# GpSimd norms the rows itself in a two-layer decoder kernel, and VectorE keeps the sums and the statistics

## The diff under test

The two instructions of each norm, and for the two outer norms the multiplication by the row of weights and the addition of the row, are issued on GpSimd, right behind its power, instead of on VectorE. VectorE keeps the additions out of PSUM, the statistics and the small products of the expert block's norm. The lengths in the build-time order are also set anew: the power from 1.03 to 0.72, the norm from 0.62 on VectorE to 0.8 on GpSimd, the rows of the outer norms 2.3 on GpSimd, sums with statistics from 1.25 to 1.45, and some others. The order of steps follows from these lengths.

```diff
@@ -71,7 +71,7 @@
 
     def normed(h, tag, ln, after, us, name=None):
 
-        return chain(h, (tag, h), after, ("dve", 0.62), ("pe", 0.25, ("one", "T", ln, h)), ("act", us))
+        return chain(h, (tag, h), after, ("pool", 0.8), ("pe", 0.3, ("one", "T", ln, h)), ("act", us))
 
     both = range(HALVES)
 
@@ -79,36 +79,37 @@
         part(h, ("in_stats", h), "dve", 1.2)
         if h == 0:
             part(h, "ctx_stats", "dve", 0.7)
-        at = part(h, ("in_stats", h), "pool", 1.03, (("in_stats", h), "dve"))
+        at = part(h, ("in_stats", h), "pool", 0.72, (("in_stats", h), "dve"))
         if h == 0:
             part(h, "ctx_stats", "pool", 0.5, ("ctx_stats", "dve"))
         at = normed(h, "in_norm", LN_IN, at, 0.4)
         if h == 0:
             chain(h, "ctx_norm", ("ctx_stats", "pool"), ("dve", 0.2), ("pe", 0.15, ("one", "CT")), ("act", 0.5))
-        part(h, ("ungated", h), "pool", 0.7, (("in_norm", h), "dve"))
+        part(h, ("ungated", h), "pool", 0.7, (("in_norm", h), "pool"))
         part(h, ("shift", h), "pe", 0.5, (("in_norm", 1 - h), "act"), opens=[(("one", "shift", h), (("shift", h), "dve"))])
-        part(h, ("shift", h), "dve", 1.25, (("shift", h), "pe"), (("ungated", h), "pool"))
-        at = part(h, ("shift", h), "pool", 1.03, (("shift", h), "dve"))
-        part(h, ("mix_norm", h), "dve", 0.62, at)
-        part(h, ("mix_norm", h), "pe", 0.25, (("mix_norm", h), "dve"), opens=[(("one", "T", LN_SHIFT, h), (("mix_norm", h), "act"))])
-        at = part(h, ("mix_norm", h), "act", 0.48, (("mix_norm", h), "pe"), (("shift", 1 - h), "pe"))
+        part(h, ("shift", h), "dve", 1.45, (("shift", h), "pe"), (("ungated", h), "pool"))
+        at = part(h, ("shift", h), "pool", 0.72, (("shift", h), "dve"))
+        part(h, ("mix_norm", h), "pool", 0.8, at)
+        part(h, ("mix_norm", h), "pe", 0.25, (("mix_norm", h), "pool"), opens=[(("one", "T", LN_SHIFT, h), (("mix_norm", h), "act"))])
+        at = part(h, ("mix_norm", h), "act", 0.57, (("mix_norm", h), "pe"), (("shift", 1 - h), "pe"))
         part(h, ("mix_kv", h), "pe", 0.9, at, opens=[(("one", "kv", h), (("mix_scan", h), "dve"))])
-        part(h, ("mix_kv", h), "act", 0.85, (("mix_kv", h), "pe"))
+        part(h, ("mix_kv", h), "act", 1.2, (("mix_kv", h), "pe"))
         part(h, ("mix_scan", h), "dve", 1.2, (("mix_kv", h), "act"), *([(("mix_scan", 0), "dve")] if h else []))
-        at = chain(h, ("mixed", h), (("mix_scan", h), "dve"), ("pe", 0.5, ("one", "mixed", h)), ("dve", 1.3), ("pool", 1.03))
-        at = chain(h, ("ln1_norm", h), at, ("dve", 2.2), ("pool", 1.03))
-        at = normed(h, "a1_norm", LN_A1, at, 0.95)
-        part(h, ("y_a1", h), "pool", 0.7, (("a1_norm", h), "dve"))
-        part(h, ("y_b1", h), "pool", 0.7, (("a1_norm", h), "dve"))
+        at = chain(h, ("mixed", h), (("mix_scan", h), "dve"), ("pe", 0.5, ("one", "mixed", h)), ("dve", 1.45), ("pool", 0.72))
+        at = chain(h, ("ln1_rows", h), at, ("pool", 2.3))
+        at = chain(h, ("ln1_norm", h), at, ("dve", 0.95), ("pool", 0.72))
+        at = normed(h, "a1_norm", LN_A1, at, 1.03)
+        part(h, ("y_a1", h), "pool", 0.7, (("a1_norm", h), "pool"))
+        part(h, ("y_b1", h), "pool", 0.7, (("a1_norm", h), "pool"))
 
     def attention_out(t, h, at, mlp):
-        at = chain(h, (t + "_out", h), at, ("pe", 1.8, ("one", "out_" + t, h)), ("dve", 1.25), ("pool", 1.03))
+        at = chain(h, (t + "_out", h), at, ("pe", 1.8, ("one", "out_" + t, h)), ("dve", 1.45), ("pool", 0.72))
         if not mlp:
             return at
-        at = normed(h, t + "_h_norm", LN_A1H if t == "a1" else LN_A2H, at, 0.48)
-        part(h, (t + "_y", h), "pool", 0.7, ((t + "_h_norm", h), "dve"))
+        at = normed(h, t + "_h_norm", LN_A1H if t == "a1" else LN_A2H, at, 0.57)
+        part(h, (t + "_y", h), "pool", 0.7, ((t + "_h_norm", h), "pool"))
         at = quarters(h, t + "_hid", at, "act", 0.85, "hid_" + t)
-        at = chain(h, (t + "_mlp", h), at, ("pe", 1.8, ("one", "mlp_" + t, h)), ("dve", 1.25), ("pool", 1.03))
+        at = chain(h, (t + "_mlp", h), at, ("pe", 1.8, ("one", "mlp_" + t, h)), ("dve", 1.45), ("pool", 0.72))
         return at
 
     def cross(t, h, at):
...
@@ -132,28 +133,30 @@
 
     def middle(h):
         at = attention_out("a1", h, (("a1", "o", A1_STEPS - 1), "dve"), True)
-        at = chain(h, ("ln2_norm", h), at, ("dve", 2.2), ("pool", 1.03))
-        at = normed(h, "a2_norm", LN_A2, at, 0.48)
-        part(h, ("y_a2", h), "pool", 0.7, (("a2_norm", h), "dve"))
-        part(h, ("y_b2", h), "pool", 1.4, (("a2_norm", h), "dve"))
+        at = chain(h, ("ln2_rows", h), at, ("pool", 2.3))
+        at = chain(h, ("ln2_norm", h), at, ("dve", 0.95), ("pool", 0.72))
...
         at = cross("xa", h, at)
         at = attention_out("xa", h, at, False)
-        part(h, ("moe_norm", h), "dve", 1.0, at)
-        part(h, ("moe_rnorm", h), "pool", 1.03, (("moe_norm", h), "dve"))
-        at = chain(h, ("moe_norm", h), (("moe_norm", h), "dve"), ("pe", 0.25, ("one", "T", LN_MOE, h)), ("act", 0.4))
+        part(h, ("moe_norm", h), "pool", 0.8, at)
+        part(h, ("moe_norm", h), "dve", 0.45, at)
+        part(h, ("moe_rnorm", h), "pool", 0.72, (("moe_norm", h), "dve"))
+        at = chain(h, ("moe_norm", h), (("moe_norm", h), "pool"), ("pe", 0.25, ("one", "T", LN_MOE, h)), ("act", 0.4))
         part(h, ("moe_route", h), "pe", 0.35, at, opens=[(("one", "route", h), (("moe_top", h), "dve"))])
         for j in range(2):
             part(h, ("moe_hid", h, j), "pe", 0.88, at, opens=[(("one", "hid_moe", h, j), (("moe_hid", h, j), "act"))])
@@ -242,7 +245,7 @@
                 part("m", ("gla", "c", s - 1, n), "dve", 1.25, (("gla", "u", s - 1), "dve"))
                 part("m", ("gla", "q", s - 1, n), "pool", 1.3, (("gla", "c", s - 1, n), "dve"))
     at = chain("m", "gla_sum", (("gla", "g", G_PAIRS - 1), "pe"), ("act", 1.1))
-    at = chain("m", "gla_rms", at, ("pe", 0.9, ("one", "GM")), ("act", 3.9), ("dve", 1.5))
+    at = chain("m", "gla_rms", at, ("pe", 0.9, ("one", "GM")), ("act", 3.9), ("dve", 2.8))
     part("m", "keys_xa", "pool", 2.3, ("gla_rms", "dve"))
     for h in both:
         rear(h)
@@ -1545,20 +1548,6 @@
                         V.tensor_scalar(spread, mean_var[:, :, 1], 1.0 + EPS, EPS * EPS, ALU.mult, ALU.add).then_inc(*by("var", ln, h))
                     else:
                         V.tensor_scalar(spread, mean_var[:, :, 1], EPS, None, ALU.add).then_inc(*by("var", ln, h))
-
-                def norm(ln, src):
-                    dve.wait_ge(*at("rstd", ln, h))
-                    for n in range(2):
-                        ins = V.tensor_scalar(normed[:, n, :], src[:, n, :], mean_var[:, n, 0:1], rstd[b][h][:, n:n + 1], ALU.subtract, ALU.mult)
-                    ins.then_inc(*by("normed", ln, h))
-
-                def affine_rows(ln, g_row, b_row):
-
-                    dve.wait_ge(*at("normed", ln, h))
-                    V.tensor_tensor(y_n, normed, bc(g_row, 2), ALU.mult).then_inc(*step())
-                    dve.wait_ge(*stepped())
-                    V.tensor_tensor(y_n, y_n, bc(b_row, 2), ALU.add).then_inc(*step())
-                    dve.wait_ge(*stepped())
 
                 def add_out(dst, other, *key):
 
@@ -1633,44 +1618,32 @@
                 add_out(x_n, x_in_h[b][h], "mixed", h)
                 stats(LN_LN1, x_n)
                 yield "mixed", h
-                norm(LN_LN1, x_n)
-                affine_rows(LN_LN1, row["ln1_g"], row["ln1_b"])
+                dve.wait_ge(*at("rows", LN_LN1, h))
                 stats(LN_A1, y_n)
                 yield "ln1_norm", h
-                norm(LN_A1, y_n)
-                yield "a1_norm", h
 
                 need("w_a1")
                 dve.wait_ge(*at("y_row", "a1", h))
                 add_out(work, more, "out_a1", h)
                 stats(LN_A1H, work)
                 yield "a1_out", h
-                norm(LN_A1H, work)
-                yield "a1_h_norm", h
                 dve.wait_ge(*at("y_sum", "a1", h))
                 add_out(work, more, "mlp_a1", h)
                 stats(LN_LN2, work)
                 yield "a1_mlp", h
                 need("w_a2")
-                norm(LN_LN2, work)
-                affine_rows(LN_LN2, row["ln2_g"], row["ln2_b"])
+                dve.wait_ge(*at("rows", LN_LN2, h))
                 stats(LN_A2, y_n)
                 yield "ln2_norm", h
-                norm(LN_A2, y_n)
-                yield "a2_norm", h
...
@@ -1836,6 +1806,20 @@
                 def ln(n):
                     pool.wait_ge(*at("var", n, h))
                     power(rstd[b][h], var_eps[b][h], "rstd", n, h)
+
+                def norm(n, src):
+                    pool.wait_ge(*at("rstd", n, h))
+                    for k in range(2):
+                        ins = G.tensor_scalar(normed[:, k, :], src[:, k, :], mean_var[:, k, 0:1], rstd[b][h][:, k:k + 1], ALU.subtract, ALU.mult)
+                    ins.then_inc(*by("normed", n, h))
+
```

(67 more changed lines are left out.)

## The program it belongs to

```python
x = x + L0_attn(layernorm(x))      # token shift, norm, a scan over time
x = x + L0_xattn(layernorm(x), ctx)  # ln1, self-attention + MLP, ln2, cross attention + MLP
x = x + L0_ffn(layernorm(x))       # quantized MLP
x = x + L1_attn(layernorm(x))      # gated linear attention, a scan over time
x = x + L1_xattn(layernorm(x), ctx, ctx)
x = x + L1_ffn(layernorm(x))       # 8 experts, top 2

def _ln(x, g, b):                  # in L0_xattn, for ln1, ln2 and the inner norms
    m = jnp.mean(x, -1, keepdims=True)
    v = jnp.var(x, -1, keepdims=True)
    return (x - m) * jax.lax.rsqrt(v + 1e-05) * g + b
```

## Baseline

| | before |
|---|---|
| time, median of 2 runs | 1067.6 us (1066.01 to 1069.19) |
| the profiled execution: own time, span | 1062.94 us, 1061.2 us |
| TensorE busy (PE) | 883.1 us, 83% |
| VectorE busy (DVE) | 721.2 us, 68% |
| ScalarE busy (ACT) | 605.6 us, 57% |
| GpSimd busy (POOL) | 436.9 us, 41% |
| chain that ended last, by engine | PE 54%, DVE 21%, ACT 14%, issue 6%, POOL 3% |
| VectorE's norm (L1552) in that chain | 2% |
| mean granted clock of TensorE | 0.91 of full speed |

### Its profile

The page is one execution under the profiler, slowest core; times in us unless marked ns, Lnnn a source line. Parts: engine busy times, 40 slices in busy tenths (PEclk is TensorE's granted clock), DMA queues, the critical chain, the costliest instruction groups (busy, mean ns, idle before and its releaser), DMA issues.

```text
span 1061.2 us, 17169 instructions
## 1 busy us (share of the span) xinstructions
PE 883.1 (83%) x6266; PEld 585.0 (55%) x6266; DVE 721.2 (68%) x1704; ACT 605.6 (57%) x1228; POOL 436.9 (41%) x457
## 2 busy tenths in 40 slices
PE   1759887999889778788995888899888887878987
PEld 0524454556668533566773345465666763256866
DVE  3756876787875468786547488778887556878622
ACT  1434885986666461465533388688766747145632
POOL 4333555556443106534122255665644321553400
PEclk9968998999999889999867799999999998889966
DMA  6510000000000000000000000000000000000000
GB/s 110 110 29 0 2 2 1 2 1 1 2 2 1 1 0 0 1 2 2 6 15 0 1 1 2 2 1 2 1 1 1 2 1 1 0 1 1 2 1 20
DMA packets 33645, 8.69 MB, mean 8 GB/s; under 512 B 23555, under 2 KB 33179, under 8 KB 33563
## 3 DMA queue, kind: packets, MB, share of 16 engines
q1 hardware_dynamic: 27840, 7.23, 3.3%
q10 hardware_dynamic: 5723, 0.37, 0.4%
HBM read 6.55 MB, written 1.05 MB: 7 GB/s over the span
## 4 chain that ended last, share of the span: by engine, by line
PE 54%; DVE 21%; ACT 14%; issue 6%; POOL 3%; DMA 1%; SPq 1%; DVEq 0%; ACTq 0%
PE psum L837 7%; PE psum L825 6%; PE psum L699 6%; PE psum L856 5%; PE psum L707 5%; ACT room_p L1163 5%; PE psum L863 4%; PE psum L684 3%; PE psum L880 3%; PE psum L997 3%; DVE nmax L1409 2%; DVE scratch L1552 2%; DVE wide_k L1506 2%; POOL room_p L1797 2%; PE psum L989 2%
## 5 line engine op out<-in xcount | busy, mean ns | idle before, releaser
L1797 POOL TENSOR_TENSOR room_p<-room_p,rrec 128x1024 f32<-128x1024 f32 (+3 forms) x128 | 159.1, 1254 | 142.4 <-DVE rrec L1413 141.6
L1163 ACT ACTIVATE room_p<-psum,nmax 128x512 f32<-128x512 f32 x256 | 172.9, 696 | 26.6 <-DVE nmax L1409 26.4
L1409 DVE TENSOR_REDUCE nmax<-psum 128x2 f32<-128x1024 f32 x128 | 154.0, 1209 | 21.8 <-PE psum L699 21.6
L1834 POOL TENSOR_TENSOR rstd<-var_eps,minus_half 128x2 f32<-128x2 f32 x96 | 67.4, 702 | 213.9 <-DVE var_eps L1547 198.0
L699 PE MATMUL psum<-wide_k,wide_q 32*128 32x512 f32 x512 | 114.8, 657 | 24.7 <-ACT room_p L1163 20.2
L1852 POOL TENSOR_TENSOR scratch<-scratch,sm 128x616 f32<-128x616 f32 x64 | 77.1, 1216 | 108.1 <-DVE sm L1588 108.1
L707 PEld LDWEIGHTS psum<-ident,room_p 128*128 128x128 f32 x640 | 72.4, 145 | 50.8 <-POOL room_p L1797 24.9
L707 PE MATMUL psum<-ident,room_p 128*128 128x128 f32 x640 | 87.9, 286 | 5.8 <-POOL room_p L1797 5.5
L856 PE MATMUL psum<-wide_k,wide_q 128*128 128x308 f32 x256 | 79.1, 438 | 7.0 <-ACT wide_q L1268 3.5
L1288 ACT ACTIVATE wide_v<-psum 77x1024 f32<-77x1024 f32 x64 | 63.6, 1017 | 30.0 <-PE psum L863 29.7
L699 PEld LDWEIGHTS psum<-wide_k,wide_q 32*128 32x128 f32 x512 | 36.4, 189 | 69.1 <-ACT room_p L1163 45.3
(11 more groups left out here) (263 smaller groups left out, 1799.5 us busy)
## 6 DMA issues: line engine op xcount, KB each, us to landing
x_in<-in_x_dram SPq DMA_DIRECT2D x8, 128.0 KB, 2.3
li_a<-in_L_xattn_a_li_w_dram SPq DMA_DIRECT2D x4, 256.0 KB, 4.5
out_dram<-x SPq DMA_DIRECT2D x8, 128.0 KB, 1.9
wq_a<-in_L_xattn_a_wq_dram SPq DMA_DIRECT2D x2, 256.0 KB, 4.4
wo_a<-in_L_xattn_a_li_w_dram SPq DMA_DIRECT2D x2, 256.0 KB, 4.1
wide_o<-in_L_ffn_w_dram SPq DMA_DIRECT2D x2, 256.0 KB, 4.0
moe_w<-in_L_ffn_w_dram SPq DMA_DIRECT2D x2, 256.0 KB
wk_a<-in_L_xattn_a_wk_dram SPq DMA_DIRECT2D x1, 256.0 KB, 5.9
```

What stands on the lines that cost most here:

```text
L1163: ins = A(p_ring[:, n % P_RING, g, :], ps[:, k, :], ACT.Exp, bias=nmax[b][:, n % 2, g:g + 1], accum_out=rsum[b][:, n % 2, g:g + 1])
L1409: V.tensor_reduce(nmax[b][:, n % 2, 2 * p:2 * p + 2], ps, AX_X, ALU.max, negate=True).then_inc(*by("row_max", n, p))
L1797: G.tensor_tensor(part_p, part_p, last(rrec[b][:, n % 2, 2 * p:2 * p + 2], T - (n % NT) * P), ALU.mult).then_inc(*by("p_scaled", n, p))
L1834: return G.tensor_tensor(dst, src, minus_half[0:src.shape[0], :].to_broadcast([src.shape[0], n]), ALU.pow).then_inc(*by(*tell))
```

## A guess before measuring

TensorE was taken to set the pace in most stages (83% busy). Gains of 9 us from VectorE's power wait and 4 us from TensorE's norm wait, 13 us together, went with a forecast of 1054 us, range 1035 to 1074.

## Timing with the edit

Run time went up by 5.4%.

The changed kernel takes 1126.6 us (median of 11 runs) against 1069.4 us: a ratio of 1.0539, 95% interval 1.0493 to 1.0585, so 5.4% slower. Times here are medians of all executions of a kernel, ratios compare the executions in its fast state alone, so that the two can differ by a few us. The profiled execution had an own time of 1112.28 us and a span of 1110.2 us; it is some 14 us faster than the median, with a mean granted clock of TensorE of 0.895 where the other executions had 0.887 to 0.891, so the trace shows 49 of the 57 us.

What follows compares the result with a forecast made beforehand.

Steps and rivals of the forecast that it cites:

- hardly changes: Latency of one norm after the move to GpSimd: two instructions at about 0.4 us on either engine, behind a 0.7 us power.
- the 79 to 95 us of the sum: Work GpSimd takes over: 55 to 71 us for the norms and 24 us for the outer norms' row operations.
- The new lengths shuffle the whole order by a few us either way.: Effect of the newly entered lengths on the build-time order of the whole kernel: a few us, faster or slower.
- VectorE's relief, 13 us: Gain from norms leaving VectorE: half of its 18.2 us power wait, about an eighth of TensorE's 35.1 us norm wait.
- The 4 us: About an eighth of TensorE's 35.1 us wait for the norm, gained as norms no longer queue behind VectorE's long reductions.
- The way to the other side: GpSimd norms 0.3 us slower per instruction, behind its long products: about 1091 us; slower by over 2% had chance 0.10.
- the 40 norms and their 0.6 us: In the slower case, some 40 norms on the chain that ended last lose 0.6 us each.

## Review

### Why the prediction was wrong

The prediction was 1054 us, 1.3% faster, with a range up to 1074 us; measured were 1126.6 us. The main cause of the outcome is a pair of losses that add: the move of the norms to GpSimd costs 1.9% when it is made with the old lengths of the order (1087.3 us, ratio 1.0190), and the new lengths cost 3.1% when the norms stay on VectorE (1106.1 us, ratio 1.0305). Their product is 1.050, and the change as a whole measured 1.0539 (1.0493 to 1.0585). The changed order itself can be taken apart in the same way: with the norms handed back to VectorE in it, the kernel loses 2.6%; with one product of 0.61 us on GpSimd in the norm's place it gains 2.0 points; and the norm's true 1.59 us costs 4.8 points.

**The latency of a norm "hardly changes".** This was the first step that failed: the prediction took two instructions of about 0.4 us on either engine. It sized GpSimd's instruction from the nearest forms in the trace, a copy of 128x128 at 284 ns and half of a 128x256 sum at 740 ns. The form that was to run, a tensor with two column operands, was in no row, and it takes 794 ns against a median of 340 ns on VectorE. The norm takes 1.59 us instead of about 0.7, and GpSimd's busy time rose by 173 us instead of the 79 to 95 us of the sum. TensorE's wait for the norm doubled, from 35.1 to 68.7 us, and the outer norms' rows added a wait of 33.8 us on VectorE. What this is worth was shown with the order of all engines held: with the norm cut to one product of 0.61 us the changed kernel took 1082.2 us, with two products and 1.25 us it took 1102.3, with its own 1.59 us it takes 1126.6. That is about 45 us for each microsecond of the norm, taken from the shortest to the longest; the steps between are not even. The front, the work ahead of the self-attention, shows it in one place: it ends at 77.8 us after the change and at 78.6 with the move alone, but at 68.5 with the norm of 0.61 us and at 68.2 before. The rows of the outer norms were not tried apart; with them on GpSimd and the short norm the whole loss is 0.6%. Part of the loss is not the wait of a consumer but the queue: idle instructions of the same size behind each power, in the kernel before, cost 1.5% (1086.7 us), and VectorE's wait for the power rose from 18.2 to 35.1 us. How much the queue alone costs stays open, since some 10 us of that run's trace lie where TensorE's products for the context took 414 instead of 272 ns.

The Trainium skill, in GPSIMD Engine Reference, section "Engine selection", puts elementwise work on VectorE and gives GpSimd as about twice as slow for two inputs and "roughly line-rate" for one. The instruction here reads one tensor and two columns, and the traces have medians of 794 against 340 ns, a factor of 2.3; the measurement decides, and GpSimd does not keep up with VectorE in this form and size. For two tensors, 128x256, the medians are 723 against 426 ns, a factor of 1.7, somewhat less than the page's two.

**"The new lengths shuffle the whole order by a few us either way."** This was the second step that failed, and it was asserted without a row. The lengths alone, with every instruction on its old engine, cost 33 us or so (1.0305). It is not the shorter power: that alone gave 1.0012. All the others without it gave 1.0259. The loss is spread over the span (8.2, 11.9, 9.5 and 6.0 us in four stretches) and sits in no single place, and which length does it stays open. So does how it does it. The order also sets how often ScalarE loads a table, at 1283 ns: 64 times with all the new lengths, 62 without the power's, 60 before and 56 with the power's alone. That can be a part at most, for the changed order loads 56 times and loses 2.6% with the norms on VectorE. Nor is it told apart whether these lengths are bad or the order of before was a lucky one among its neighbours. Closer lengths do not make a better order by themselves: the move is cheaper with the norm entered as 0.62 (1.0190) than as 0.8 with the other new lengths (1.0539), though both are far below the true 1.59. Nor are they useless: with 1.6 entered, the other new lengths kept, the changed kernel took 1098.2 us, 2.7 points less than with 0.8.

**VectorE's relief, 13 us.** The prediction counted 9 us from VectorE's wait for the power and 4 us from TensorE's wait for the norm. The sum was not refuted, but it is small against the two losses. With the changed order held, the norms on VectorE took 1096.6 us (ratio 1.0259), and a GpSimd norm of 0.61 us took 1082.2 us (1.0058): 14 us by the medians, two points or some 21 us by the ratios. A few of them are the shorter norm (0.61 against at least 0.68 us, at 45 us for a microsecond some 3 us or more), and the order was made for norms on GpSimd, so 13 us is compatible and not proved. VectorE's wait for the power did vanish, 18.2 to 0.2 us on the engine that norms. The 4 us did not show: even for the norm of 0.61 us TensorE waited 35.7 us, against 35.1 before.

**The way to the other side.** The prediction named it: a norm that costs 0.3 us more per instruction, behind GpSimd's products, 1091 us. The instruction costs 0.45 us more, and the move alone took 1087.3 us. The mechanism was right, as the later front and TensorE's doubled wait show; it was given too small a chance, and the lengths came on top. That the two numbers are so close is partly luck, since the 40 norms and their 0.6 us were not measured.

### What to carry to other kernels

Before moving an instruction to another engine, find that very form on that engine, its operation and kinds of operands included; here a copy and half a sum of the same shape were off by a factor of two to three. Where a build-time order follows from entered lengths, a change of lengths is a change of its own: time it apart from the move, since here it lost no less than the move did (3.1% and 1.9%, with intervals that overlap a little). Before freeing an engine, ask whether the one that takes the work stands in the same chain: GpSimd stood in every norm already, for the power, and after the move it did 27.6 us of the front almost without a gap.

### What the runs showed of the hardware

On GpSimd the two-column instruction of 128x128 took a median of 792 to 794 ns in the changed kernel whatever tile it read, 797 to 800 in the run of the move alone, and 797 on constants. Products of the same engine with a broadcast column follow the size: 612, 1039, 1466 and 1892 ns for 256, 512, 768 and 1024 elements, by estimate from these four about 1.67 ns an element and 185 ns once. So one product over 256 elements (0.61 us) costs less than one two-column instruction over 128, and two products (1.25 us) less than two of those (1.59 us), though they pass over the data twice.

The same 6266 products kept TensorE busy for 883.1 us in the kernel before and for 897.0 us in the run with only the power's length changed, which took the same time; the mean granted clock was 0.91 and 0.897. The busy time of TensorE is thus no measure of what an order costs here. In the front, the same products for the context took 272 ns in seven of the eleven traces and 414 ns in four, with a granted clock of 1.00 in the profile either way. In the trace with idle norms that made about 10 us, so a difference of this size between two single traces need not come from what was changed.
